# The delta-rule scan with a turned state in PSUM, row-major products, and all eight batches in one step

### What is the reference?

```python
def step(S, ch):
    Q, K, V, bt = ch
    Kb = K * bt
    Vb = V * bt
    A = jnp.eye(C, dtype=dt) + jnp.tril(jnp.einsum('bhcd,bhed->bhce', Kb, K), -1)
    T = solve_triangular(A.astype(jnp.float32), jnp.broadcast_to(I32, A.shape), lower=True).astype(dt)
    W = T @ Kb
    U = T @ Vb
    St = S.swapaxes(-1, -2)
    mid = U - W @ St
    O = Q @ St + jnp.einsum('bhcd,bhed->bhce', Q, K) * M @ mid
    S_new = S + mid.swapaxes(-1, -2) @ K
    return (S_new, O)
S, Os = jax.lax.scan(step, S0, (Qc, Kc, Vc, Bc))
o = Os.transpose(1, 0, 3, 2, 4).reshape(B, L, H, D)
o = o * jax.lax.rsqrt(jnp.mean(o * o, axis=-1, keepdims=True) + EPS) * rms_w
```

### What was edited?

The state is kept turned and is accumulated in a PSUM bank of its own; ScalarE copies it to SBUF each chunk. The state's addition and both transposes leave VectorE's part of the scan: its one step per chunk is a 128x256 subtraction. All eight batches go in one step. The products change operand roles and no longer share columns: five sets of 32 products (K with the state, Q with the state, inverse, state update, output), each with 32 moving columns, in place of two sets with 64 and one with 32. There are 6 products of zeros per chunk in place of 7; they are added (start=False) to banks that are in use, or overwritten later. Gram products and solves start one group earlier (three are done or begun ahead of the scan). Since v and the output are now rows, the project pass gains one 128x512 transpose per tile and the finish pass loses one.

```diff
@@ -1381,7 +1381,8 @@
...
-        v_out = [sb(f"v_out{i}", [P, TILE]) for i in range(2)]
+        v_cols, v_rows = sb("v_cols", [P, TILE]), [sb(f"v_rows{i}", [P, TILE]) for i in range(2)]
+        v_weighed = sem("v_weighed")
...
-                    dve.tensor_tensor(v_out[u][:, :], silu_v[u][:, :], beta[u][:, :], ALU.mult)\
-                       .then_inc(out_ready, 1)
+                    dve.tensor_tensor(v_cols[:, :], silu_v[u][:, :], beta[u][:, :], ALU.mult)\
+                       .then_inc(v_weighed, 1)
+
+                def turn_v(t, u):
+                    dve.wait_ge(v_weighed, t + 1)
+                    dve.transpose(v_rows[u][:, :], v_cols[:, :]).then_inc(out_ready, 1)
 
...
-                sweep(dve, TILES, [(2, heads_turn), (2, sum_k), (0, quant_max), (2, sum_q), (0, quant_scale),
+                sweep(dve, TILES, [(2, heads_turn), (2, sum_k), (0, quant_max), (2, turn_v), (2, sum_q), (0, quant_scale),
...
         CG = GROUP // CH
-        HB = BATCH // 2
+        HB = BATCH
...
-        lower = [sb(f"lower{i}", [P, CH, CH]) for i in range(2)]
-        tinv = [sb(f"tinv{i}", [P, CH, CH]) for i in range(2)]
+        lower = [sb(f"lower{i}", [P, CH, CH]) for i in range(3)]
+        tinv = [sb(f"tinv{i}", [P, CH, CH]) for i in range(3)]
...
-        S = [sb(f"S{h}", [P, HB, HD]) for h in range(2)]
-        ST = [sb(f"ST{h}", [P, HB, HD]) for h in range(2)]
-        rT = [sb(f"rT{h}", [P, HB, CH]) for h in range(2)]
-        r = [sb(f"r{h}", [P, HB, CH]) for h in range(2)]
-        mid = [sb(f"mid{h}", [P, HB, HD]) for h in range(2)]
+        ST, r, mid = (sb(name, [P, HB, HD]) for name in ("ST", "r", "mid"))
         ps_g = [ps(f"dl_g{i}", [P, 8, 2, CH]) for i in range(2)]
-        ps_s = [ps(f"dl_s{h}", [P, HB, 128]) for h in range(2)]
-        ps_m = [ps(f"dl_m{h}", [P, HB, CH]) for h in range(2)]
-        idle_in, ps_idle, idle_set = sb("idle_in", [P, 512], BF16), ps("dl_idle", [P, 512]), sem("idle_set")
+        ps_r, ps_m, ps_o, ps_st = (ps(f"dl_{name}", [P, 2 * HB, HD]) for name in ("r", "m", "o", "st"))
 
         k_loaded, v_loaded = [sem(f"dl_k_loaded{i}") for i in range(2)], [sem(f"dl_v_loaded{i}") for i in range(2)]
+        kr_loaded = [sem(f"dl_kr_loaded{i}") for i in range(2)]
         grammed, gram_taken, lt_copied = sem("grammed"), sem("gram_taken"), sem("lt_copied")
         l_turned, eyed, solve = sem("l_turned"), sem("eyed"), [sem(f"solve{i}") for i in range(2)]
         t_ready, zeroed, passed = sem("t_ready"), sem("dl_zeroed"), sem("dl_passed")
-        read_s, rt_ready, r_ready = sem("read_s"), sem("rt_ready"), sem("r_ready")
-        mid_done, mid_ready, out_done = sem("mid_done"), sem("mid_ready"), sem("out_done")
-        s_added, st_ready, o_copied, o_stored = sem("s_added"), sem("st_ready"), sem("o_copied"), [sem(f"o_stored{i}") for i in range(2)]
+        read_k, read_q, r_ready = sem("read_k"), sem("read_q"), sem("r_ready")
+        mid_done, mid_ready, st_done, out_done = sem("mid_done"), sem("mid_ready"), sem("st_done"), sem("out_done")
+        st_ready, o_copied, o_stored = sem("st_ready"), sem("o_copied"), [sem(f"o_stored{i}") for i in range(2)]
+        idle_in, idle_set = sb("idle_in", [P, 512], BF16), sem("idle_set")
         eye, eye_filled = sb("eye", [P, CH, CH]), sem("eye_filled")
-        STEPS = 2 * CG
+        STEPS = CG
         QUARTERS = 4
 
 
-        HALF = 11
+        HALF = 15
         SOLVE = 2 * (CH - 1)
 
 
-
-        ALONE_AT = {1: 3, 2: 1, 5: 3, 6: 1, 7: 1}
-        TAKE_AT = {1: 0, 3: 1, 5: 2, 7: 3}
-        PAIRS_AT = {9: 4, 10: 1, 11: 1, 13: 4, 14: 1}
-        LAST_AT = {k: (3, 1, 1)[k % 4 - 1] for k in range(16) if k % 4}
-
-
-        GRAM_PLACES = {0: (0,), 1: (1,), 2: (2,), 3: (3,)}
+        GRAM_AT = {1: (0,), 2: (1, 2), 3: (3,)}
 
...
                 load_k(1)
                 load_v(0)
                 load_k(2)
+                load_k(3)
                 for g in range(GROUPS):
                     if g + 1 < GROUPS:
                         load_v(g + 1)
-                    if g + 3 < GROUPS:
-                        load_k(g + 3)
+                    if g + 4 < GROUPS:
+                        load_k(g + 4)
                 for u in range(2):
                     sp.wait_ge(o_stored[u], 16 * GROUPS // 2)
 
...
             def _(pe):
                 def gram(g, quarters):
                     if quarters[0] == 0:
-                        pe.wait_ge(k_loaded[g % 2], 48 * (g // 2 + 1))
+                        pe.wait_ge(k_loaded[g % 2], 32 * (g // 2 + 1))
                     for quarter in quarters:
                         n = QUARTERS * g + quarter
                         if n >= 2:
@@ -1793,67 +1786,61 @@
                                                kq_in[g % 4][rows, :, 8 * quarter + i, :], start=True, stop=True)
                         mm.then_inc(grammed, 1)
 
-                def stay_awake(times):
+                def stay_awake(bank, times):
 
                     for _ in range(times):
-                        pe.matmul(ps_idle[:, :], idle_in[:, 0:P], idle_in[:, :], start=True, stop=True)
+                        pe.matmul(bank[:, :, :].rearrange("p a d -> p (a d)"), idle_in[:, 0:P], idle_in[:, :],
+                                  start=False, stop=True, skip_group_check=True)
+
+                def products(c, out, stationary, moving, start):
+
+                    for b in range(HB):
+                        n = b * CG + c
+                        for rows in heads():
+                            mm = pe.matmul(out[rows, b, :], stationary[rows, n, :], moving[rows, b, :],
+                                           start=start and b == 0, stop=b == HB - 1, skip_group_check=True)
+                    return mm
 
                 def scan(g):
-
-                    def while_waiting(place):
-                        stay_awake(3 if place % 2 else 2)
-                        if g + 2 < GROUPS and place in GRAM_PLACES:
-                            gram(g + 2, GRAM_PLACES[place])
-
+                    kq, rows_k, inverse = kq_in[g % 4], ak[g % 4], tt[g % 2]
                     for c in range(CG):
-                        at = [g * STEPS + 2 * c + h for h in range(2)]
-                        for h in range(2):
-                            if g == 0 and c == 0:
-                                pe.wait_ge(zeroed, 4)
-                            else:
-                                pe.wait_ge(st_ready, at[h] - 1)
-
-                                wait_before_product(pe, passed, o_copied, at[h] - 1)
-                            for b in range(HB):
-                                n = (HB * h + b) * CG + c
-                                for rows in heads():
-                                    mm = pe.matmul(ps_s[h][rows, b, 0:64], ST[h][rows, b, :], kq_in[g % 4][rows, :, n, :],
-                                                   start=(b == 0), stop=False, skip_group_check=True)
-                            mm.then_inc(read_s, 1)
-                        while_waiting(2 * c)
+                        at = g * STEPS + c
+                        if at == 0:
+                            pe.wait_ge(zeroed, 1)
+                        else:
+                            pe.wait_ge(st_ready, at)
+                        products(c, ps_r, kq[:, 0, :, :], ST, True).then_inc(read_k, 1)
+                        if at > 0:
+                            wait_before_product(pe, passed, o_copied, at)
+                        products(c, ps_o, kq[:, 1, :, :], ST, True).then_inc(read_q, 1)
+                        if at > 0:
+                            stay_awake(ps_st, 1)
                         if c == 0:
                             pe.wait_ge(t_ready, g + 1)
-                        for h in range(2):
-                            wait_before_product(pe, passed, r_ready, at[h] + 1)
-                            for b in range(HB):
-                                n = (HB * h + b) * CG + c
-                                for rows in heads():
-                                    mm = pe.matmul(ps_m[h][rows, b, :], tt[g % 2][rows, n, :], r[h][rows, b, :],
-                                                   start=True, stop=True)
-                            mm.then_inc(mid_done, 1)
-                        stay_awake(2)
-                        for h in range(2):
-                            wait_before_product(pe, passed, mid_ready, at[h] + 1)
-                            for b in range(HB):
-                                n = (HB * h + b) * CG + c
-                                for rows in heads():
-                                    mm = pe.matmul(ps_s[h][rows, b, 32:96], mid[h][rows, b, :], ak[g % 4][rows, :, n, :],
-                                                   start=False, stop=(b == HB - 1), skip_group_check=True)
-                            mm.then_inc(out_done, 1)
-                        while_waiting(2 * c + 1)
+                            pe.wait_ge(kr_loaded[g % 2], 16 * (g // 2 + 1))
```

(236 more changed lines are left out.)

1 line of the change is left out of this document (removed).

### What does the profiler show before the change?

How to read it: one execution, slowest core, us unless ns; L and a number is a source line. 1 busy time by engine, 2 the same in 40 slices (tenths; PEclk the granted TensorE clock), 3 DMA queues, 4 the chain that set the end, 5 groups by cost and what they waited for, 6 DMA issues and landing times. The chain is left out here.

```text
span 1549.1 us, 37784 instructions
## 1 busy us (share of the span) xinstructions
PE 1319.9 (85%) x13575; PEld 997.3 (64%) x13575; DVE 1302.1 (84%) x2872; ACT 890.2 (57%) x1651; POOL 183.1 (12%) x114
## 2 busy tenths in 40 slices
PE   4899979999999999999969997437777776788887
PEld 3676656777777777777758886424454444566666
DVE  7776469999999999999969997288777882999996
ACT  3664258777777777777858885111111211666674
POOL 3340001100000000000032222000000000221121
PEclk9899999999999999999979999569878999899998
DMA  9000024334444444444405555602222001011110
GB/s 243 4 1 2 8 68 119 120 117 122 122 119 122 119 122 120 120 119 115 125 24 145 155 154 156 252 23 85 85 85 85 31 31 64 28 62 61 61 61 21
DMA packets 122266, 142.31 MB, mean 92 GB/s; under 512 B 8768, under 2 KB 78752, under 8 KB 121120
## 3 DMA queue, kind: packets, MB, share of 16 engines
q1 hardware_dynamic: 118720, 135.50, 29.7%
q10 hardware_dynamic: 3424, 5.10, 0.9%
HBM read 106.49 MB, written 34.08 MB: 91 GB/s over the span
## 5 line engine op out<-in xcount | busy, mean ns | idle before, releaser
L1225 ACT ACTIVATE glu_a<-moe_a,b1s 128x512 f32<-128x512 f32 x256 | 176.7, 690 | 120.2 <-DVE a_lo L1302 66.9
L1278 DVE TENSOR_TENSOR glu_a<-glu_a,gate_row 128x512 f32<-128x512 f32 x256 | 176.0, 688 | 0.0
L1123 PE MATMUL moe_a<-x_hi,w_hi 128*128 128x512 f32 x256 | 129.3, 505 | 5.2 <-DVE w_lo L1287 5.2
L1302 DVE TENSOR_TENSOR a_lo<-glu_a,a_hi 128x512 fp32r<-128x512 f32 x192 | 131.9, 687 | 0.7 <-PE moe_y L1153 0.7
L1201 ACT ACTIVATE a_hi<-glu_a 128x512 fp32r<-128x512 f32 x192 | 120.6, 628 | 2.2 <-DVE glu_a L1278 2.0
L1270 DVE SCALAR_TENSOR_TENSOR glu_a<-glu_a,keyT 128x512 f32<-128x512 f32 x128 | 101.0, 789 | 0.1
L1125 PE MATMUL moe_a<-x_hi,w_lo 128*128 128x512 f32 x256 | 100.7, 393 | 0.0
L1124 PE MATMUL moe_a<-x_lo,w_hi 128*128 128x512 f32 x256 | 100.6, 393 | 0.0
L1125 PE MATMUL moe_b<-x_hi,w_lo 128*128 128x512 f32 x256 | 100.2, 391 | 0.0
L1124 PE MATMUL moe_b<-x_lo,w_hi 128*128 128x512 f32 x256 | 100.2, 391 | 0.0
L1123 PE MATMUL moe_b<-x_hi,w_hi 128*128 128x512 f32 x256 | 100.1, 391 | 0.0
(11 more groups left out here) (282 smaller groups left out, 3437.7 us busy)
## 6 DMA issues: line engine op xcount, KB each, us to landing
gate_row<-gate_scratch SPq DMA_DIRECT2D x256, 256.0 KB, 3.3
kq_in<-kq_scratch SPq DMA_DIRECT2D x8, 1024.0 KB, 7.6
acc<-in_L_attn_inputs SPq DMA_DIRECT2D x8, 512.0 KB, 7.0
kq_scratch<-q_out SPq DMA_DIRECT2D x16, 256.0 KB, 2.3
xq_scratch<-qT SPq DMA_DIRECT2D x16, 256.0 KB, 2.1
v_scratch<-v_out SPq DMA_DIRECT2D x16, 256.0 KB, 2.4
k_scratch<-k_out SPq DMA_DIRECT2D x16, 256.0 KB, 2.8
k_rows_scratch<-k_rows SPq DMA_DIRECT2D x16, 256.0 KB, 3.2
```

Source lines behind the costliest of these rows:

```text
L1123: pe.matmul(bank[:, :], w1_hi[:, e, s, :], hi, start=True, stop=False)
L1225: act.activation(glu_a[e % 4][:, :], ps_a[u][:, :], ACT.Gelu_apprx_sigmoid, bias=w["b1"][:, 0, e:e + 1]).then_inc(a_glu, 1)
L1278: dve.tensor_tensor(a, a, gate_row[e % 4][:, :], ALU.mult).then_inc(weighted, 1)
L1302: dve.tensor_tensor(a_lo[i % 2][:, :], glu_a[e % 4][:, :], a_hi[i % 3][:, :], ALU.subtract)\
```

### How fast was the old version?

| what | value |
|---|---|
| median of 3 runs | 1541.93 us |
| the profiled execution's own time, its span | 1551.13 us, 1549.1 us |
| project, 850 to 900 us: busy PE, DVE | 50.00, 46.53 us of 50 |
| delta scan: first residue, last output copy | 1029.2, 1302.4 us |
| finish, 1360 to 1400 us: busy PE, DVE | 34.83, 38.77 us of 40 |
| a 128x512 transpose on DVE in project, in finish | 711, 708 ns |
| DVE per half chunk: residue subtract and transpose | 268, 311 ns |
| DVE per half chunk: state addition and transpose | 283, 311 ns |
| DVE, 128x256 product out of PSUM (Gram mask) | 422 ns |
| DVE, one solve column (multiply, subtract; mean) | 326, 342 ns |
| instruction transfers (queue q8) | 87 packets, 1.43 MB |

### What was predicted before the run?

The prediction took scan TensorE and VectorE as both near their limit, with TensorE gaining work, project TensorE-bound and finish VectorE-bound; 29 + 24 - 8 - 17 - 8 + 5 + 3 - 11 = +17 us gave 1558 us, range 1508 to 1588.

### What happened to the run time?

Run time went up by 5.2%.

The kernel takes 1621.99 us in the median (1617.45 to 1623.77) against 1540.31 before: a ratio of 1.0517 with an interval of 1.0476 to 1.0557, 5.2% slower. The profiled executions have spans of 1622.0 and 1549.1 us. (The medians differ by 81.7 us; the profiled execution of the kernel before, 1551.13 us, lay above its median.) The 72.9 us between them divide by pass as follows; the borders are the end of the transpose of the first inverse (its start and length in the trace) and the end of the last copy of the output.

A forecast was written before the change was run, and what follows sets the result against it.

The forecast's parts named there:

- the gaps: Scan, TensorE: 4,096 more weight loads cross 32 more instruction-transfer gaps of 0.75 us each, adding 24 us.
- The narrow products, +29 us: Scan, TensorE: five narrow sets replacing two wide and one narrow add 0.9 us per chunk, 29 us in all.
- Zero products and clock, -8 and -8 us: Scan: one product of zeros fewer saves about 8 us; granted clock rising from 0.85 towards 1.00 saves an estimated 8.
- The dense stream: Scan, TensorE: a steadier stream may bring the granted clock from 0.85 towards 1.00, estimated to save 8 us.
- VectorE's waits, -17 us: Scan: TensorE's waits for VectorE, 8.8 + 8.5 us, vanish and give back 17 us.
- The way to the faster side: Scan: gaps hide in remaining waits, clock recovers fully; chunk about 7.5 us, kernel about 1505 us; chance of faster 0.32.
- The extra transpose in project: Project pass, TensorE-bound: one more transpose, 0.71 us on a VectorE at 93%, costs about 3 us.
- the solves moved ahead of the scan: Before the scan: solves moved there cost about 5 us.
- The transpose saved in finish: Finish pass, VectorE-bound: one transpose fewer gives back 16 x 0.708 = 11 us.

### Why was the prediction wrong?

**The main cause.** After the change TensorE runs at the rate at which its instructions arrive. They come in blocks of 256 instructions, 128 weight loads and 128 matmuls, and one block takes 3.4 to 4.8 us in the last group, 3.82 in the mean of the scan. The five narrow sets of products per chunk and the doubled instructions of fp32 need 320 pairs where the old form needed 192. Over the scan with its Gram and zero products that is, by the program, 11,709 pairs in place of 7,904, or 91.5 blocks in place of 61.8. The traces bear the count out: within the scan the instruction queue moved 91 packets of 16 KB after the change and 62 before. 349.6 us over 91.5 blocks is 3.82 us for one, and this is the whole scan: 76.2 us longer than before. The shortest proof: with only 128 tiny products of zeros per chunk put into the old kernel, in place of five large ones, its scan had 91 packets too, and it went from 1549.0 to 1640.5 us (5.9% against the change's 5.2%), while leaving those five out without putting anything in their place (60 packets) left it at 1549.2.

**The mechanism was seen, its price was not.** The prediction named the gaps, counted 128 pairs between them and 32 more gaps, and priced a gap at its visible length of 0.75 us: 24 us. That is the step that failed. The gap is not a fixed toll for crossing a border; it is what remains of a period of some 3.8 us after 128 pairs have been executed. The old last group had it already: restarts 3.90 us apart with a gap of 0.80. An added block costs up to its full period, and much of the work between the gaps comes free. By the period the sum is 91.5 x 3.9, the period of the old last group, = 357 us for the scan, against the measured 349.6. The old scan was not at this limit throughout: 61.8 blocks in 273.4 us are 4.43 us for one. The 29.7 added blocks thus cost 2.6 us each in effect (76.2 over 29.7), over three times the 0.75 put down. The prediction's own terms (29 for narrow products, 24 for gaps, less 8, 17 and 8) gave +20 where +76.2 was measured.

The Trainium skill's page "Runtime: NRT & Kernel Launch", in its section "Instruction fetch mechanics", also has blocks of 16 KiB or 256 instructions that the sequencer fetches through a DMA queue of its own. It calls the cost of a block's border "mostly hidden", since issue is slower than the fill. The traces agree with the block's size (1.95 MB in 119 packets, 128 pairs between gaps) and disagree on the cost: the 256 instructions from 1361.21 us on are issued in about 2 us and their successors come 3.47 us after them, so the border shows as idle time at nearly every block, mostly 0.8 to 2.3 us. The measurement decides.

**The narrow products, +29 us: double counting.** The execution of five narrow sets in place of two wide ones and a narrow one (0.69 us for 64 loads with 32 columns, 0.93 with 64) was added to the gaps. Most of it falls inside the period. TensorE's busy time in the scan rose by 9.7 us only (207.1 to 216.7), and doubling the zero products of the new kernel showed what more of it costs: 46 us more of busy TensorE, 9 us more of time by the ratios, 16 by the raw times.

**Zero products and clock, -8 and -8 us.** One zero product fewer per chunk was to save 8 us; going by the 9 to 16 us that six more per chunk cost the new kernel, it is worth 1.5 to 2.7. The clock did not recover but fell, 0.89 to 0.73 in the scan. Neither matters much: without five zero products per chunk the old kernel had a clock of 0.71 and its old time, and the new kernel with twice its zero products had 0.85 and was not faster. The dense stream that the prediction hoped for never came: TensorE was busy for 62% of the new scan (216.7 of 350 us) against 76% of the old one.

**VectorE's waits, -17 us: right that they vanish, worth nothing.** VectorE lost 60 us of work and the waits for it disappeared from TensorE's rows, and no time came back: TensorE's time now goes by the blocks. VectorE now waits 155.7 us for the product with the state.

**The way to the faster side** was that the gaps hide in waits and a chunk falls to 7.5 us. The new kernel with bf16 operands in its five sets, so that each product is one pair of instructions in place of two, went below that: 210.9 us for 32 chunks, 6.6 us each, and 1484.2 us in all against 1549.0, where 1505 was named. So the single step of eight batches and its chain of waits do not keep the kernel from being faster than before. What that run cannot tell is how much of its gain needs fewer instructions and how much comes from shorter products on the chain; its 6,589 pairs are 51.5 blocks (51 packets in the trace), 4.1 us for one, still close to the same period.

**The other passes.** The extra transpose in project and the solves moved ahead of the scan were put at 3 + 5 us and cost 2.8 together. The transpose saved in finish was put at 16 x 0.708 = 11 us and gave 6.1 (finish lasted 243.5 to 247.0 us in three traces with the transpose and 238.1 to 240.3 in three without): not every microsecond of VectorE there ends in the kernel's time. Both are small beside the scan.

### What carries over to other kernels?

Count an engine's instructions per period as a resource like its busy time: where gaps marked "issue" come after a constant number of instructions, measure from restart to restart and multiply that period by the number of blocks for a time that the stretch will hardly go below, since the length of the gap only tells how much work happened to fit. A change that splits wide small products into narrow ones, or keeps fp32 operands that take two pairs each, can relieve every engine and still lose. Products of zeros that keep the clock up are worth a trial without them: here, leaving out five of seven changed the clock and not the time.

### What did the runs show of the hardware?

- The new kernel's TensorE stream of small products is supplied with 256 instructions per 3.82 us in the mean, about 15 ns an instruction, while the products themselves are issued at 64 pairs in 0.69 us, about 5 ns an instruction. The packets of the instruction queue within the scan (62 before, 91 after, 91 with the tiny zero products, 60 without the five, 92 with twice the zero products, 51 with bf16 operands) agree with the blocks counted from the program (61.8, 91.5, 92.5, 60.5, 93.0, 51.5).
- The supply slows when large loads run. The kernel after has three matmul gaps of over 4 us, ending at 1131.8, 1178.2 and 1226.0 us (4.13, 4.41 and 4.80), and before each the DMA queues move a group's loads at some 300 to 410 GB/s; in the last group, without such loads, none is over 2 us. The instruction packet is late there: it comes 3.8 to 4.0 us after the restart before it, where the last group has 1.1 to 2.5, and TensorE goes on 2.4 to 2.6 us behind it, as there. That the loads cause it was not tried, and a gap of some 3 us that ends at 1339.2 us has none near it.
- The granted clock of the scan went from 0.89 to 0.71 when TensorE lost 12 us of 207 us of busy time, with no change of the kernel's time. A low clock in the rows is not by itself a loss.
